# The inverse deviation of a layer norm goes through PSUM: ScalarE writes it over the variance, VectorE multiplies from there

## The diff under test

ACT's exponential now writes its result over the variance in the PSUM bank instead of into `rstd_l`. DVE's product reads it there. The semaphore that frees the bank, so far given by ACT's logarithm, is given by DVE's product, and ACT waits between its two instructions on a semaphore of its own. No instruction is added, taken away or moved in any queue.

```diff
+VARIANCE_SIDE = [n["side"] for n, step in STEPS2 if step[0] == "variance"]
...
-        normed, xn_ready = sem("normed"), sem("xn_ready")
+        rstd_logged, xn_ready = sem("rstd_logged"), sem("xn_ready")
...
                     act.wait_ge(side_full, use + 1)
-                    nc.scalar.activation(rstd[:, 0:w], side(use)[:, 0:w], ACT.Ln, bias=lncols[:, 0:1]).then_inc(side_free[use % 2], 1)
-                    act.wait_ge(side_free[use % 2], use // 2 + 1)
-                    nc.scalar.activation(rstd[:, 0:w], rstd[:, 0:w], ACT.Exp, scale=-0.5).then_inc(rstd_ready, 1)
+                    nc.scalar.activation(rstd[:, 0:w], side(use)[:, 0:w], ACT.Ln, bias=lncols[:, 0:1]).then_inc(rstd_logged, 1)
+                    act.wait_ge(rstd_logged, n["ln"] + 1)
+                    nc.scalar.activation(side(use)[:, 0:w], rstd[:, 0:w], ACT.Exp, scale=-0.5).then_inc(rstd_ready, 1)
...
-                    center, _, rstd = norm_tiles(l)
+                    center, use = norm_tiles(l)[0], VARIANCE_SIDE[n["ln"]]
                     v.wait_ge(rstd_ready, n["ln"] + 1)
-                    nc.vector.tensor_tensor(center[:, 0:w], center[:, 0:w], rstd[:, 0:w], ALU.mult).then_inc(normed, 1)
-                    v.wait_ge(normed, n["ln"] + 1)
+                    nc.vector.tensor_tensor(center[:, 0:w], center[:, 0:w], side(use)[:, 0:w], ALU.mult).then_inc(side_free[use % 2], 1)
+                    v.wait_ge(side_free[use % 2], use // 2 + 1)
```

## The program it belongs to

```python
def ffn_layer(x, g, bln, W1, b1, W2, b2):
    mu = x.mean(-1, keepdims=True)
    var = ((x - mu) ** 2).mean(-1, keepdims=True)
    xn = (x - mu) / jnp.sqrt(var + 1e-05) * g + bln
    hg = xn @ W1 + b1
    a, gate = jnp.split(hg, 2, -1)
    return a * jax.nn.gelu(gate, approximate=False) @ W2 + b2
...
h = _layernorm(x, axis=-1) * (1 + cb) + sb          # ahead of the six layers
for i in range(DEPTH):
    x = attn_layer(shift_tokens(x), Wqkv[i], q_scale[i], k_scale[i], Wo[i]) + x
    x = ffn_layer(shift_tokens(x), ln_g[i], ln_b[i], W1[i], b1[i], W2[i], b2[i]) + x
```

## Baseline

| | |
|---|---|
| median of 3 runs | 1091.44 us (1089.85 to 1093.57) |
| the profiled execution | 1093.97 us |
| its span, slowest core (core 3) | 1092.2 us |
| spans of the 8 cores | 1081.6 to 1092.2 us |
| busy on core 3 | PE 991.4, DVE 767.9, ACT 518.1, POOL 464.7 us |
| local layers on core 3 | from about 504 us to 1088.5 us |

### Profiler output for the unedited kernel

The page is one execution under the profiler, slowest core; times in us unless marked ns, Lnnn a source line. Parts: engine busy times, 40 slices in busy tenths (PEclk is TensorE's granted clock), DMA queues, the critical chain, the costliest instruction groups (busy, mean ns, idle before and its releaser), DMA issues. The chain is left out here.

```text
span 1092.2 us, 19813 instructions; the slowest of 8 cores (1081.6 to 1092.2 us)
## 1 busy us (share of the span) xinstructions
PE 991.4 (91%) x7220; PEld 652.5 (60%) x7220; DVE 767.9 (70%) x1135; ACT 518.1 (47%) x984; POOL 464.7 (43%) x409
## 2 busy tenths in 40 slices
PE   5779889988998899997998899999999999998997
PEld 2444335433544345445766677677777777777876
DVE  3776785678566865664677688678878877876663
ACT  3524334433443344442455466455755655654542
POOL 4223764366445653555443253334424434332220
PEclk9999999999999989999989999899999999999999
DMA  8147115311432133704200003100400500500000
GB/s 202 42 113 158 30 49 121 86 41 41 105 87 48 44 87 78 144 3 106 67 2 2 1 1 61 39 1 2 98 2 2 97 2 1 98 2 2 1 2 6
DMA packets 85071, 56.51 MB, mean 52 GB/s; under 512 B 57744, under 2 KB 67438, under 8 KB 84078
## 3 DMA queue, kind: packets, MB, share of 16 engines
q1 hardware_dynamic: 84592, 54.72, 23.0%
q10 hardware_dynamic: 384, 0.52, 0.2%
HBM read 23.63 MB, written 0.13 MB: 22 GB/s over the span
## 5 line engine op out<-in xcount | busy, mean ns | idle before, releaser
L491 ACT ACTIVATE pt<-ps 128x460 f32<-128x460 f32 (+3 forms) x256 | 128.8, 518 | 216.8 <-PE ps L642 139.0
L409 POOL TENSOR_TENSOR keysum<-pt,keysum 128x460 f32<-128x460 f32 (+3 forms) x148 | 165.0, 1115 | 112.7 <-ACT pt L491 102.2
L789 DVE TENSOR_REDUCE mpart<-ps 128x1 f32<-128x1024 f32 (+3 forms) x128 | 141.1, 1118 | 69.9 <-PE ps L614 63.0
L1253 POOL TENSOR_TENSOR probs<-probs,rden_l 86x944 f32<-86x944 f32 (+4 forms) x50 | 87.6, 1751 | 207.4 <-DVE rden_l L1585 207.4
L1244 POOL TENSOR_TENSOR rot<-parts 128x344 f32<-128x344 f32 (+6 forms) x96 | 89.5, 937 | 142.2 <-DVE parts L1554 142.1
L641 PE MATMUL ps<-qx,kx 128*128 128x460 f32 (+3 forms) x256 | 118.2, 462 | 17.3 <-ACT pt L491 16.6
L660 PE MATMUL ps<-pt,vv 128*64 128x460 f32 (+3 forms) x512 | 110.9, 545 | 0.0
L1418 PE MATMUL ps<-qk 32*86 32x118 f32 (+4 forms) x1600 | 103.7, 268 | 4.7
L1418 PEld LDWEIGHTS ps<-qk 32*86 32x86 f32 (+4 forms) x1600 | 82.9, 149 | 32.9 <-issue 18.0
L641 PEld LDWEIGHTS ps<-qx,kx 128*128 128x128 f32 x256 | 49.5, 193 | 80.4 <-issue 62.2
L642 PE MATMUL ps<-qm,km 128*128 128x460 f32 (+3 forms) x256 | 92.9, 363 | 0.0
(11 more groups left out here) (170 smaller groups left out, 1930.0 us busy)
## 6 DMA issues: line engine op xcount, KB each, us to landing
kx<-shared_a SPq DMA_DIRECT2D x48, 128.0 KB, 2.4
km<-shared_a SPq DMA_DIRECT2D x48, 128.0 KB, 2.4
kx<-shared_b SPq DMA_DIRECT2D x24, 256.0 KB, 3.2
shared_a<-in_Wqkv SPq DMA_DIRECT2D x24, 256.0 KB, 6.2
qx<-shared_c SPq DMA_DIRECT2D x64, 64.0 KB, 2.0
wv_l<-in_Wqkv SPq DMA_DIRECT2D x6, 512.0 KB, 6.3
wo_l<-in_Wo SPq DMA_DIRECT2D x6, 512.0 KB, 5.3
qm<-shared_c SPq DMA_DIRECT2D x32, 64.0 KB, 2.8
```

Source lines behind the costliest of these rows:

```text
L409: nc.gpsimd.tensor_tensor(out, new, old, ALU.mult if first else ALU.add).then_inc(summed[False], 1)
L491: nc.scalar.activation(pt[:, (KB * n + kb) % PT_BUFFERS, q], score_bank(x)[:, q], ACT.Exp, scale=DH ** -0.5).then_inc(pt_ready, 1)
L789: nc.vector.tensor_reduce(mpart[:, h % 2, i, k:k + 1], slot(n)[:, 0:k1 - k0], AX.X, ALU.max)\
L1253: nc.gpsimd.tensor_tensor(buf, buf, rden[0:queries, j % 2, :].unsqueeze(2) .to_broadcast([queries, HEADS_AT_ONCE, keys]), ALU.mult).then_i ...
```

## Measured

About level: a run takes 0.46% less time than it did.

The changed kernel took 1088.2 us (median of 11 runs) where the kernel before took 1093.9 beside it: ratio 0.9954, 95% interval 0.9937 to 0.9971. The profiled execution took 1089.14 us. Some executions of an eight-core program fall into a second, slower state in which one die runs at a lower clock; medians of time are over all executions, while ratios, intervals and medians of spans leave that state out, so a ratio need not be the quotient of the medians beside it.

What follows compares the result with a forecast made beforehand. PE, busy 91%, was taken as the bound, so DVE's time counts only where PE or its feeders wait. Gains 0.40 + 0.45 + 0.49 + 0.20 + 0.18 = 1.7 us, off 1091.44, give 1089.7 us; range 1085.8 to 1092.8.

Steps and rivals of the forecast that it cites:

- The product with one input in PSUM: DVE's product at the norms: 0.33 us at 172 columns and 0.42 at 258, whatever POOL does.
- The wait moved onto the offset: Line 1621 behind the product takes over the wait; `xn` comes about 0.1 us after POOL's end.
- Holding the bank: PSUM bank held about 0.8 us longer, until the product ends; PE writes it some 8 us later: no cost.
- Norms 1 and 10: Norm 1: earlier "max", then line 1629 and PE, 0.45 us; norm 10: PE's idle time for `xn`, 0.49 us.
- ACT's write into PSUM: ACT's exponential at the norms: price taken as unchanged, bounds -0.06 and +0.06 us.
- all behind it moves up by 0.40: Norm 0: last table of line 1219 takes 0.69 us instead of 1.09, order behind it kept; gain 0.40 us.
- rival 2: Norm 0's second line 1615 slips past the long cast, `xa` ready 4.4 us earlier: 1079.5 to 1085.7 us; chance 0.07.
- the second line 1615 is short: Norm 0, sign of a wrong prediction: the second line 1615 was expected to stay above 4 us.
- more than this idle time can't be won: Norm 9: gain limited to ACT's 0.20 us idle for line 1575; norms 4 and 7, by ACT's idle, 0.09 each.
- the other five look alike: Norms 2, 5, 6, 8, 11 taken to be like norm 3, where DVE's 0.5 us vanish in slack: gain nothing.
- rival 1: All of DVE's time counts, also at norms given little or nothing: 5.5 us in all, 1085.9 us; chance 0.10.

Runs made afterwards that it cites:

- second measurement: The changed kernel timed once more, no edit, against the kernel before: 1087.66 us beside 1089.68, ratio 0.9981.
- the kernel with all in SBUF: Changed kernel's semaphores with the operands of the kernel before, bank held until the product, against the kernel before: 1091.52 us, 1.0010.
- the wait on POOL's cast: Changed kernel with POOL waiting for `xa` before its long entry cast, against the kernel before: 1083.13 us beside 1090.93, 0.9927.
- The two runs above: Against the kernel before: norms 4 to 7 alone changed, 1090.62 us, 0.9996; gelu alone in PSUM, norms untouched, 1085.71 us, 0.9958.

## Afterwards

### Why the prediction was right and where it was wrong

The forecast of 1.7 us and "about no change" held in sign and roughly in size (2.6 at the norms, 2.1 by the second measurement), and 1088.2 us lies in the range of 1085.8 to 1092.8. But its sum holds two errors in opposite directions, 0.40 too much and 1.26 too little, so that it came as near as it did is in part luck. So is the place in the range: the forecast was counted from 1091.4, and the kernel before stood at 1093.9 in this measurement.

**Right.** The product with one input in PSUM takes 334 ns where two in SBUF took 338 alone, and doesn't wait for POOL. The wait moved onto the offset, which ends 0.15 us behind POOL's instruction at norm 1 and 0.11 at norm 10. Holding the bank costs nothing. Norms 1 and 10 gave 0.43 and 0.49 where 0.45 and 0.49 stood, and 2, 3, 8, 11 nothing. ACT's write into PSUM moved by 28 ns, inside its bounds. The Trainium skill's fixed cycles for a PSUM source (VectorE: DVE Perf Modes, "The TRN2 errata") would have added 65 ns to each product, an estimate from its figures: the row has 4 ns less, and the row decided.

**Wrong: norm 0, forecast 0.40, measured 0.** The failed step is "all behind it moves up by 0.40: first line 1615, the cast of line 1228, then again line 1230 before the second line 1615". The last table did become 0.41 us shorter, but the order didn't stay: the offset's first instruction, not the second, stands behind the long cast, and loses what the table gave. I had weighed that the order could change to the good (rival 2), and not to the bad. The prediction named "the second line 1615 is short" as a sign of being wrong, and the second took 0.53 us. How narrow it is, single cores show. On core 3 of the changed kernel's second execution the first offset got in ahead of the long cast, as forecast: the offsets took 1.19 and 4.17 us, and PE came after 6.46 us, 0.32 earlier. With the operand in SBUF, core 0 of the kernel with only the layer norms changed slipped past the cast:

```profile
505.37 0.66 DVE L1612 TENSOR_TENSOR parts<-parts 128x480 f32<-128x480 f32 x1 [3.18 <-ACT parts L1331]
506.06 1.60 DVE L1616 TENSOR_SCALAR xa<-parts,gates 64x480 f32<-64x480 f32 x2
507.35 0.46 POOL L1229 CAST identb<-ident 128x128 bf16<-128x128 f32 x1
...
507.76 4.02 POOL L1231 CAST maskqb<-probs 96x4608 bf16<-96x4608 f32 x1
```

Its product took 0.66 us where the same instruction took 1.20, both offsets are done at 507.66, and PE starts 2.68 us after the exponential. Cores 0 and 7 of the kernel with all in SBUF did the same. So rival 2's mechanism is real and worth its 4 us, but the edit doesn't bring it about; the wait on POOL's cast does.

**Wrong: norms 4, 5, 6, 7 and 9, forecast 0.38 together, measured 1.64.** The failed step is "more than this idle time can't be won", by which norms 4, 7 and 9 were sized, and "the other five look alike", which gave norms 5 and 6 nothing. Norm 4 shows both parts of the error. Before:

```profile
759.20 0.35 ACT L1330 ACTIVATE rstd_l<-rstd_l 128x172 f32<-128x172 f32 x1
...
768.04 1.86 POOL L1253 TENSOR_TENSOR probs<-probs,rden_l 94x1008 f32<-94x1008 f32 x1 [5.42 <-DVE rden_l L1585]
...
768.94 1.51 DVE L1635 TENSOR_TENSOR hidden<-hidden,gelu 128x516 f32<-128x516 f32 x1 [0.99 <-ACT gelu L1336]
...
770.38 1.19 DVE L1571 TENSOR_REDUCE negmax<-ps 94x8 f32<-94x1008 f32 x1
...
772.73 0.80 DVE L1642 SCALAR_TENSOR_TENSOR xa<-ps,ffcols,xb 64x172 f32<-64x172 f32 x2
...
773.58 1.54 PE L1373 MATMUL ps<-xa,shared_a 128*128 128x172 f32 x8 [0.23 <-DVE xa L1642]
```

After:

```profile
756.39 0.32 ACT L1331 ACTIVATE ps<-rstd_l 128x172 f32<-128x172 f32 x1
...
761.05 0.48 ACT L1308 ACTIVATE aoT_l<-ps 128x376 f32<-128x376 f32 x1 [0.79 <-PE ps L1449]
761.43 1.03 ACT L1291 ACTIVATE probs<-probs 94x1008 f32<-94x1008 f32 x1
...
764.86 1.86 POOL L1254 TENSOR_TENSOR probs<-probs,rden_l 94x1008 f32<-94x1008 f32 x1 [5.13 <-DVE rden_l L1586]
...
765.93 1.35 DVE L1636 TENSOR_TENSOR hidden<-hidden,gelu 128x516 f32<-128x516 f32 x1 [1.16 <-ACT gelu L1337]
...
767.20 1.19 DVE L1572 TENSOR_REDUCE negmax<-ps 94x8 f32<-94x1008 f32 x1
...
769.55 0.80 DVE L1643 SCALAR_TENSOR_TENSOR xa<-ps,ffcols,xb 64x172 f32<-64x172 f32 x2
...
770.41 1.54 PE L1374 MATMUL ps<-xa,shared_a 128*128 128x172 f32 x8
```

Count from the norm's exponential, which is 2.81 us earlier in the second fence than in the first. POOL's next product comes after 8.84 us, then 8.47: 0.37 earlier. The gelu's product stands still beside it and ends 0.55 us behind POOL's in both, so as much earlier too; the "max", the sum behind the down projection and PE's next projection follow, at 14.38 and then 14.02. I had stopped at ACT's exponential for the scores, as if the path went through ACT alone; it goes on in DVE's own queue, to a point 14 us behind the norm at which PE waits for DVE. The two runs above show it: the gain arises at the norm itself, and half of it disappears once the gelu's product no longer stands beside POOL.

A part of the rest stood in the trace of the kernel before. At norm 9:

```profile
970.74 0.64 PE L1496 MATMUL ps<-xn,w 128*85 128x120 f32 x4 [0.29 <-DVE hidden L1629]
```

PE itself waits 0.29 us there for DVE's sums of the gate, the same wait that the prediction counted at norm 1. The weight load of the same line waits 0.46 us with it, and 0.33 and 0.34 us at norms 4 and 7; in the changed kernel nothing waits at this place at any of the three. How the rest divides between this wait and others no run shows.

That is rival 1 in part: DVE's time counts at five of the norms that I had given little or nothing.

The smaller part: even ACT's exponential gained 0.19 us at norm 4 and not 0.09. It starts at 761.43 while the row ahead of it ends at 761.53; such ends are not a bound, and idle time from them is read about 0.1 us too small.

Two figures of the prediction don't come out of its rows, and neither enters the sum. The products lose some 14 us by waiting, not 11, if each is set against its undisturbed length. And 1091.4 - 1.3 - 4.4 to 6.2 gives 1083.9 to 1085.7, so rival 2's 1079.5 is 4.4 us too low.

**What stays open.** Why the first offset at norm 0 is passed over by both casts in a row, and in the kernel before by neither (there the second offset is, by the long one), no run settles. Nor does one show why the last low-clock stretch begins earlier in the changed kernel, or which share of the first ratio is the chance of low-clock stretches; that was read from the clocks of the cores.

### What to carry to other kernels

Where DVE stands still beside POOL, look at each DVE instruction in turn, and ask for each where its operands lie: freeing one moves the wait to the next in the queue, and freeing that one too was worth more than the edit itself (0.9912 beside 0.9981). Most of that came at one place, norm 0, where one wait on POOL did as much (0.9927); at the layer norms it gave 0.65 us. Behind a saving on a busy engine in the middle of a block, follow that engine's own queue to the next place at which the engine that bounds the kernel waits for it, and don't stop at the first engine that was busy anyway. With effects below the spread of the slowest core, distances between marks on all eight cores tell to 0.02 us what the time can't.

### What the runs showed of the hardware

- A DVE product with two SBUF inputs, or an fp32 offset from SBUF to SBUF, stands still until the end of a POOL instruction on SBUF that runs when it starts; with one input in PSUM the product doesn't (334 ns against 1538 in the median, 693 against 1186 for the gelu's), nor does the offset (455 against 1081). The Trainium skill (SBUF — State Buffer, "SBUF: two separate sides") has the shared port pair as an exclusive lock, held for the whole instruction by whoever starts first. The first half agrees, and DVE's product held a table of POOL in its turn (1.09 us in place of 0.69). Of the second half, norm 0 shows that an instruction which already stands waiting can be passed over by two POOL instructions in a row, 5.16 us in all.
- The offset has its price for PSUM: 780 ns for 480 columns against 534 from SBUF undisturbed. Beside POOL it is worth paying.
- ACT writes PSUM 26 to 28 ns faster than SBUF: 318 against 346, and 607 against 633 for the gelu.
- PE idle for 4.4 us ahead of its first projection had a stretch at clock 0.50, the lower of the two levels, that began in the last 2.4 us of that idle time or up to 0.9 us behind it, on all eight cores of the kernel before and of the changed one (on core 3 of the former 0.50 over 516 to 520 us). With 0.43 us idle there the clock stayed at 1.00, and so it did on the three cores of other kernels that slipped past the cast.
